# Moving GpSimd's transfers, the experts' numbers and the order of the last blocks in a deformable convolution with a mixture of experts

**Trace summary.** One profiled execution on the slowest core, in us unless ns is written; L12 is line 12 of the kernel. 1 busy time (PEld: TensorE's weight loads), 2 busy tenths in 40 slices (PEclk: granted clock), 3 DMA queues, 4 the chain that ended last, 5 costly groups with the idle time before them and its releaser, 6 DMA issues.

```text
span 3096.7 us, 54155 instructions
## 1 busy us (share of the span) xinstructions
PE 2602.5 (84%) x14164; PEld 2107.1 (68%) x14164; DVE 2144.1 (69%) x6795; ACT 1501.9 (49%) x3547; POOL 1940.9 (63%) x1842
## 2 busy tenths in 40 slices
PE   6687878987888979889799888999788888988776
PEld 3476657775777757777677767777677777776662
DVE  4787867677677777768677777778677777774322
ACT  3444435553555535555455535555355455554441
POOL 2577766567766576666766677666767676664314
PEclk9899889998999989999899989999899999999895
DMA  5998878888888878888888878898888898985433
GB/s 166 346 333 306 316 273 281 305 272 280 313 311 308 286 271 302 300 286 290 316 302 299 292 265 312 309 319 294 288 292 302 288 320 297 311 293 196 142 113 119
DMA packets 344289, 868.16 MB, mean 280 GB/s; under 512 B 45868, under 2 KB 162740, under 8 KB 343864
## 3 DMA queue, kind: packets, MB, share of 16 engines
q0 software_dynamic: 193664, 684.44, 63.2%
q1 hardware_dynamic: 150328, 180.28, 17.3%
HBM read 723.90 MB, written 140.65 MB: 279 GB/s over the span
## 4 chain that ended last, share of the span: by engine, by line
PE 58%; DVE 11%; POOL 9%; issue 9%; DMA 7%; ACT 4%; SPq 1%; ACTq 0%; POOLq 0%; DVEq 0%
PE ps_conv L1192 19%; PE ps_y L1234 10%; PE ps_f L1212 10%; DVE samp L886 6%; PE ps_t L1168 5%; DMA patch<-patch_table,idx_ring 5%; POOL patch L581 5%; PE ps_m L1125 4%; POOL z_rows L534 3%; PE ps_n L1304 2%; PE ps_f L1203 2%; ACT zinT L701 2%; PE ps_n L1267 1%; PE ps_n L1301 1%; ACT samp L671 1%
## 5 line engine op out<-in xcount | busy, mean ns | idle before, releaser
L886 DVE SCALAR_TENSOR_TENSOR samp<-patch,w_ring,samp 128x256 f32<-128x256 f32 x3456 | 1503.4, 478 | 432.3 <-ACT samp L671 428.7
L581 POOL DMA_INDIRECT patch<-patch_table,idx_ring x1152 | 1242.0, 1078 | 759.1 <-DVE samp L886 501.7
L1192 PE MATMUL ps_conv<-convw,sampT 128*128 128x256 f32 x4608 | 1156.6, 394 | 71.9 <-ACT sampT L678 71.5
L1192 PEld LDWEIGHTS ps_conv<-convw,sampT 128*128 128x128 f32 x4608 | 864.6, 199 | 180.8 <-ACT sampT L678 81.6
L671 ACT ACTIVATE samp<-patch,w_ring 128x256 f32<-128x256 f32 x1152 | 541.7, 512 | 347.8 <-DMA patch<-patch_table,idx_ring 344.2
L678 ACT COPY sampT<-ps_t 128x512 f32<-128x512 f32 x576 | 337.5, 586 | 336.7 <-PE ps_t L1168 335.0
L1234 PE MATMUL ps_y<-w2s,hT 128*128 x1304 | 357.9, 398 | 164.3 <-DVE yout L920 90.3
L1212 PE MATMUL ps_f<-zinT,w1e 128*128 128x128 f32 x2400 | 338.2, 285 | 104.7 <-ACT zinT L701 104.7
L1212 PEld LDWEIGHTS ps_f<-zinT,w1e 128*128 128x128 f32 x2400 | 309.1, 195 | 148.4 <-ACT zinT L701 140.3
L1168 PE MATMUL ps_t<-ident,samp 128*128 128x128 f32 x2304 | 365.3, 283 | 42.2 <-DVE samp L886 42.0
L1234 PEld LDWEIGHTS ps_y<-w2s,hT 128*128 128x128 f32 x1304 | 229.0, 192 | 239.0 <-issue 218.2
(11 more groups left out here) (158 smaller groups left out, 2032.3 us busy)
## 6 DMA issues: line engine op xcount, KB each, us to landing
zin<-z_rows SPq DMA_DIRECT2D x326, 136.0 KB
y_rows<-yout SPq DMA_DIRECT2D x326, 128.0 KB
patch_table<-xt SPq DMA_DIRECT2D x96, 256.0 KB
patch<-patch_table,idx_ring POOLq DMA_INDIRECT x1152, 6.2
xb<-xg SPq DMA_DIRECT2D x34, 512.0 KB, 6.8
out<-outT SPq DMA_DIRECT2D x32, 512.0 KB, 4.7
xa<-xg SPq DMA_DIRECT2D x26, 512.0 KB, 8.5
patch_table<-acc SPq DMA_DIRECT2D x16, 256.0 KB
```

What stands on the lines that cost most here:

```text
L581: nc.gpsimd.indirect_dma_start(patch[:, n % GRING], None, table, bass.IndirectOffsetOnAxis(idx_ring[:, g % RING, s:s + 1], 0)).then_inc(s_ ...
L886: ins = nc.vector.scalar_tensor_tensor(samp[:, n % SRING], src, w_ring[:, g % RING, c, s:s + 1], samp[:, n % SRING], ALU.mult, ALU.add)
L1192: ins = nc.tensor.matmul(dst, sampT[:, j % TRING, h, cc], convw[:, k, cc], start=False, stop=(k == TAPS - 1 and cc == CC - 1), skip_group_ ...
```

**Timings so far.**

- time, median of 3: 3098.19 us (3097.29 to 3101.39)
- profiled execution: 3098.65 us, span 3096.7 us
- PE busy: 2602.5 us (84%)
- PEld busy: 2107.1 us (68%)
- DVE busy: 2144.1 us (69%)
- ACT busy: 1501.9 us (49%)
- POOL busy: 1940.9 us (63%)
- chain that ended last: PE 58%, DVE 11%, POOL 9%, issue 9%, DMA 7%, ACT 4%
- DMA over the span: 868.16 MB, mean 280 GB/s

**Computes.**

```python
x = x + deform_conv(_ln_c(x))            # (4, 256, 64, 64), float32
t = _to_tokens(x)                        # 4 * 4096 tokens of 256
t = t + moe(_ln_t(t))

def deform_conv(x):                      # 3x3 taps, offsets and a mask of its own per position
    off, mask = conv2d(x, p_weight) + p_bias
    sampled = bilinear(x, positions + off) * sigmoid(mask)   # four corners per tap
    return einsum('bckhw,ock->bohw', sampled, w) + bias

def moe(z):                              # 8 experts, the best 2 per token
    rw, re = top_k(softmax(z @ router_w.T), 2)
    rw = rw / rw.sum(-1)
    return z + sum_e combine[:, e] * (gelu(z @ w1[e] + b1[e]) @ w2[e] + b2[e])
```

**Modification.** It has three parts. GpSimd's eight gathers of results go from places 21 to 35 among the 36 patch gathers to places 1 to 17, and its eight scatters of tokens from places 13 to 20 to places 19 to 35; a chunk's blocks start at the next iteration's step 0, six steps later than before. TensorE asks for the four numbers of experts one block earlier than it uses them, and both engines load them without the check of their range. Blocks from step 720 on are three steps apart, their fetch stands five steps before them, and in these steps a block's first multiplication comes 4 steps, its second 8 and its sum 9 steps after its transposition (before: 0, 1 and 4 steps, with steps of one block each).

```diff
+COLLECT_AT = (1, 3, 5, 8, 10, 12, 14, 17)
+SPREAD_AT = (19, 21, 23, 26, 28, 30, 32, 35)
+FILL_AT = (20, 25, 29, 33)
...
-        ready = (FIRST[c] + n - 1 + LAG_R) * PAIRS + 12
+        ready = (FIRST[c] + n - 1 + LAG_R + 1) * PAIRS
         for _ in range(BLOCKS[c]):
             step = max(step + 1, ready)
-            while step // PAIRS < last_b and step % 3 == 2:
+            while step % 3 == 2 if step // PAIRS < last_b else step % 3:
                 step += 1
             begins.append(step)
-        done = (step + PAIRS - 1) // PAIRS
+        done = (step + (9 if step // PAIRS < last_b else 0) + PAIRS - 1) // PAIRS
...
-FETCH, RESULT, SUMMED, STORED = -2, 1, 4, 5
+FETCH, BEGUN, HIDDEN, RESULT, SUMMED, STORED = (-2, -5), (0, 0), (0, 4), (1, 8), (4, 9), (5, 10)
+OPENING, WEIGHTS_NEXT = (-2, -1), (0, 1)
+NUMBERED = (0, 6)
+
+def is_late(b):
+    return BEGINS[b] >= (FIRST[-1] + LAG_B) * PAIRS
...
-                    if 13 <= s < 13 + SLOTS and on["R"]:
-                        spread(s - 13)
-                    if s == 17 and on["M"]:
+                    if s in COLLECT_AT and on["O"]:
+                        collect(COLLECT_AT.index(s))
+                    if s == 16 and on["M"]:
                         rsqrt_tiles()
-                    if s == 19 and on["A"]:
+                    if s == 20 and on["A"]:
                         rsqrt_channels(a)
-                    if 21 <= s < 21 + ZROWS // ZDMAS and chunk_over:
-                        fill_ends(s - 21)
-                    if 21 <= s < 21 + 2 * SLOTS and s % 2 and on["O"]:
-                        collect((s - 21) // 2)
+                    if s in SPREAD_AT and on["R"]:
+                        spread(SPREAD_AT.index(s))
+                    if s in FILL_AT and chunk_over:
+                        fill_ends(FILL_AT.index(s))
...
                         _, got = nc.values_load_multi_w_load_instructions(
-                            block_e[0:1, b:till], engines=[mybir.EngineType.PE], min_val=0, max_val=E - 1)
+                            block_e[0:1, b:till], engines=[mybir.EngineType.PE], min_val=0, max_val=E - 1,
+                            skip_runtime_bounds_check_because=CLAMPED)
...
# ScalarE
-                    if (b := block_at(i, j, 0)) is not None:
+                    if (b := block_at(i, j, BEGUN)) is not None:
                         if b == 0:
                             first_weights(b)
                         take_block(b)
-                        if b + 1 < NBLOCKS and chunk_of_block(b + 1) == chunk_of_block(b):
-                            first_weights(b + 1)
+                        if not is_late(b):
+                            next_weights(b)
+                    if (b := block_at(i, j, HIDDEN)) is not None:
                         hidden_block(b)
-                    if (b := block_at(i, j, FETCH)) is not None and b and b in BLOCK0:
+                    if (b := block_at(i, j, WEIGHTS_NEXT)) is not None and is_late(b):
+                        next_weights(b)
+                    if (b := block_at(i, j, OPENING)) is not None and b and b in BLOCK0:
                         first_weights(b)
...
# TensorE
-                    if (b := block_at(i, j, 0)) is not None:
+                    if (b := block_at(i, j, BEGUN)) is not None:
                         take_block(b)
+                    if (b := block_at(i, j, NUMBERED)) is not None:
+                        expert_of(b)
                     if (b := block_at(i, j, RESULT)) is not None:
                         result_block(b)
-                    if (b := block_at(i, j, 0)) is not None:
+                    if (b := block_at(i, j, HIDDEN)) is not None:
                         hidden_block(b)
```

More of the change, by code:

```diff
@@ L60 @@
 LOADS = 4
+CLAMPED = "list_blocks counts experts from 0 and takes the minimum with E - 1"
+COLLECT_AT = (1, 3, 5, 8, 10, 12, 14, 17)
+SPREAD_AT = (19, 21, 23, 26, 28, 30, 32, 35)
+FILL_AT = (20, 25, 29, 33)
 def constant_columns():
@@ L348, in build @@
         N_PAD = 4 * TABLES
-        last = max(JOINS[-1] + 1, (BEGINS[-1] + STORED) // PAIRS) + 1
+        last = max(JOINS[-1] + 1, (BEGINS[-1] + STORED[1]) // PAIRS) + 1
         def active(i):
@@ L371, in block_at, with blocks_at @@
         def block_at(i, j, phase):
-            return begins_at.get(i * PAIRS + j - phase)
+            return next(iter(blocks_at(i, j, phase)), None)
+        def blocks_at(i, j, phase):
+            found = [begins_at.get(i * PAIRS + j - phase[late]) for late in range(2)]
+            return [b for late, b in enumerate(found) if b is not None and is_late(b) == late]
         def chunk_of_block(b):
@@ L387, in block_bank @@
         def block_bank(b):
-            return ps_t[1] if b % 2 and BEGINS[b] >= (groups + LAG_B) * PAIRS else ps_f
+            return ps_t[1] if b % 2 and is_late(b) else ps_f
         def before_in_bank(b):
@@ L481, in body @@
                         store_block(b)
-                    if (b := block_at(i, j, FETCH)) is not None:
+                    for b in blocks_at(i, j, FETCH):
                         fetch_block(b)
@@ L686, in expert_of @@
                         _, got = nc.values_load_multi_w_load_instructions(
-                            block_e[0:1, b:till], engines=[mybir.EngineType.Activation], min_val=0, max_val=E - 1)
+                            block_e[0:1, b:till], engines=[mybir.EngineType.Activation], min_val=0, max_val=E - 1,
+                            skip_runtime_bounds_check_because=CLAMPED)
                         experts.update(zip(range(b, till), got))
@@ L696, in first_weights, with next_weights @@
                     nc.scalar.copy(w1e[:, b % WRING].unsqueeze(1), w1s[:, bass.ds(e, 1)]).then_inc(s_w1e, 1)
+                def next_weights(b):
+                    if b + 1 < NBLOCKS and chunk_of_block(b + 1) == chunk_of_block(b):
+                        first_weights(b + 1)
                 def take_block(b):
```

**Effect.** The edit saved 4.2% of the run time.

The changed kernel takes 2969.02 us (median of 4 runs, 2964.55 to 2973.17), the kernel before took 3098.13 us beside it: a ratio of 0.958, 95% interval 0.9565 to 0.9598. The profiled execution's span is 2968.4 us.

A forecast was written before the change was run, and what follows sets the result against it. During the convolution the prediction took TensorE's own work, broken by its sequencer's pauses, as the bound. From 3098 us it took 42 (loads), 5 (GpSimd's transfers) and 44 (end): 3007 us, 8 in 10 between 2965 and 3050.

The forecast's parts named there:

- The loads: Before TensorE's second multiplication during the convolution: no check and asking a block ahead gain 42 us of at most some 77.
- GpSimd's transfers: While the convolution runs: spreading them evenly takes out bunches but the bytes stay, a gain of 5 us.
- The later start: Chunks' blocks starting later: counted only as 55 blocks after the convolution at 2.4 us, 132 us.
- The end: From the last convolution matmul to the end of the span: 207 us in place of 251, a gain of 44.
- A block at 2.4 us: After the convolution: another block's work between a block's two multiplications brings it from 2.93 to 2.4 us.
- A join between blocks at 4 us: After the convolution: ten joins run between blocks at perhaps 4 us of TensorE each, 40 us.
- the routing of the last groups: After the last convolution matmul: 5 us set aside for it.
- The last two joins: Behind the last blocks: only two joins follow, 30 us with the latency of their gathers.
- The slow side: In-order engines stall in the interleaved end and late scatters delay fetches: about 3115 us; slower by over 0.2%: chance 0.06.

**Why the prediction was right in sign and range, and where its steps missed.**

The main cause. The largest part of the 129 us (3098 to 2969 us, ratio 0.958) is the range check of the loaded experts' numbers on TensorE's sequencer, 1.14 us for four numbers, during which TensorE ran out of work. With the check left out on both engines and nothing else changed, the kernel took 0.985 of the time before (48 us); left out on TensorE alone it took 0.986 (43 us), and TensorE's idle time ahead of a block's second multiplication that the profile calls "issue" fell from 47.1 us to 1.7 and 2.5 us. The later start of chunks together with GpSimd's new places took the kernel to 0.989 (35 us), of which the later start alone gives 9 us (0.997). The new order of the last blocks took it to 0.990 (30 us). These three make 0.964 if multiplied, and the change 0.958. Part of the other 18 us can be named: with later chunks, the part after the last convolution matmul is 270 us long in the old order and 227 us in the new one, so the order is worth 43 us there (some 6 us of it may be the check's), against 27 us without the later start. The rest, some 8 us, is within the intervals.

The prediction was 3007 us, with 2965 to 3050 us as its range; the measured 2969 us lies near the low end. That it lies inside is partly luck: the work before the last convolution matmul gained far more than forecast, the end some 20 us less, and the two errors offset each other.

- The loads. They were to give 42 us, out of at most 77 us of pauses. Measured 43 to 50 us: right in size, and also in that only part of the pauses counts (84 loads, 55 waits). The reason given, that the load's latency would pass under queued work because it is asked for a block ahead, was wrong: leaving out the check and asking ahead took 0.984 of the time, leaving out the check alone 0.985. The 1.0 us of latency was already hidden, and the pause was 1.14 us of register operations and assertions behind the load.
- GpSimd's transfers. The step that failed: "Spreading GpSimd's transfers evenly takes out bunches, but the bytes stay; I count 5 us". With the later start it gave 35 us; less the 9 us of the later start alone that is 26 us, five times the forecast. The bytes do stay, but they were not the limit: in iteration 37, 26.2 MB went in 80 us (328 GB/s) with the new places, where 26.6 MB took 89 us (299 GB/s) with the old. There a patch gather started every 2.6 to 2.7 us with a scatter between each two, over 5.1 us a pair, and with the new places two took 4.31 us. Whether the scatters or the earlier gathers of results gave this was not separated.
- The later start. Its cost was in the forecast (55 blocks in the end), its gain was not. With GpSimd's places unchanged it shortened the iterations that open a chunk by 4 to 16 us (24: 92.4 to 87.1 us; 20: 93.3 to 77.1 us). In those iterations the routing of the last group, the scatters and the table of blocks already held the patches back, and they now hold three blocks or none in place of four. Up to the last convolution matmul it gave 35 us by the profile, of which an estimated 14 to 20 us is work that moved behind it; 20 us came back there.
- TensorE's clock had no term. In iteration 20 the granted clock was 0.85 before (1082 to 1175 us) and 0.96 with the later start alone (1076 to 1153 us). How much of the gain is clock and how much is waiting, no run separates.
- The end. It was to fall from 251 to 207 us and fell from 250 to 227 us. A block at 2.4 us was about right (2.21 us): the wait for gelu between a block's two multiplications is gone from the chain. A join between blocks at 4 us was right too: six blocks and a join take 17.4 us (2822.56 to 2840.01 us between like pieces of the chain), less 6 x 2.21 us leaves 4.2 us. It counted ten such joins, and there are nine. The two terms that missed are at the edges. From 2741 to 2793 us only eleven blocks were begun in 52 us, some 20 us more than eleven blocks and two joins need at these prices, where 5 us had been set aside for the routing of the last groups. The last two joins took 37 us (2931 to 2968 us) and not 30, with one wait of 14.55 us while the last chunk's results were stored, gathered and mixed. These prices add up to 216 of the 227 us.
- The slow side. Stalls of in-order engines on each other in the interleaved end were named, at 3115 us. They are real, at the some 20 us just estimated. The waits by engine from 2737 to 2796 us:

```profile
POOL ve_b L546 <- DVE mv_b L927: 22.5, 1, 22.5
...
DVE acc L1070 <- DMA ygot<-y_rows,yslot: 12.6, 5, 5.3
...
PE ps_y L1263 <- DVE yout L948: 10.5, 4, 4.1
```

GpSimd stands idle for 22.5 us until 2742.46 us, for statistics of the last group that VectorE makes. Only then does it issue eight scatters, and after them, from 2754.29 us, the gathers of results. VectorE mixes the gathered results ahead of the next block's sum, and TensorE waits for that sum. In this part of the program the scatters stand ahead of the gathers of results, as they did before the change. That another order there would free the engines is argued from the chain and was not tried.

Loads, GpSimd and the chunks' start were forecast at 47 us together, and the last convolution matmul ends 105 us earlier by the profile, some of it moved work; the end was forecast at 44 us and gave 23 us, with four blocks and a join more in it. The sum came closer than its terms.

**What to carry to other kernels.**

A number loaded into a register of the engine that sets the pace cost here what its sequencer executed behind the load (1.14 us of checks for four numbers), not the load's latency (1.0 us), which passed while the engine had queued work. Look at the load's own line for what comes with it. Before the check is left out, the range has to be sure where the numbers are made; here they are counted from 0 and cut off at the last expert. Where one engine issues transfers for several consumers, compare the rate at which the most urgent kind starts with the consumer's step, beside the total of bytes or busy time: in iteration 37 it was over 5.1 us a pair against 4.4 us needed. And a part of a schedule that only moves a start by a few steps needs its own term in a sum: here it gave 35 us in one stage, part of it by moving four blocks out of it, and took 20 us in the next.

**What the runs showed of the hardware.**

- Four checks of a loaded number cost TensorE's sequencer 1.14 us (151 ns and 18 ns each, started 0.286 us apart); loading the four took 1.0 us at the median, 2.2 us at most, and this cost nothing that could be measured: with the numbers asked for a block ahead the kernel took 0.984 of the time, without that 0.985.
- With nearly the same transfers (26.2 and 26.6 MB), the 16 DMA engines' busy share was 0.94 at 328 GB/s where GpSimd issued them in its new places, and 0.88 at 299 GB/s in the old ones (iteration 37).
- One of GpSimd's scatters of 128 rows took 5.66 to 5.67 us in each of five iterations of the kernel before that open a chunk, against a median of 1.00 us; why is open.
- In an iteration that opened a chunk TensorE's granted clock averaged 0.85 before (1082 to 1175 us, 71 of 93 us busy), while its neighbours with 81 of 90 us busy ran at 1.00, the 2.4 GHz level. TensorE was busy for 1.07 us of the 5 us from 1105 us on, and from 1110 to 1115 us the granted clock was 0.50, the 1.2 GHz level.
